# Throwaway TensorE products in two waits of a twelve-layer decoder kernel

## The edit

Twelve products of the identity with 512 columns of `hT` are put ahead of TensorE's wait for the scaled q and k, once the four q/k products have been copied out of their banks. In the selected layer one such product ends each step from the first that multiplies with values (s = 3) to the last before the first output product (s = 11). They write bank 7 and nothing reads them.

```diff
             @block.tensor
             def _(pe):
+                def keep_busy(count):
+
+                    for n in range(count):
+                        nc.tensor.matmul(k.ps[:, 7, :], k.ident[:], k.hT[:, 0, :], start=True, stop=True)
+
...
                     elif kind == "qkT":
                         if c == 0:
+                            copies(pe, L.nch * 2)
+                            keep_busy(12)
                             pe.wait_ge(k.sel_ready, TT)
...
                         i.then_inc(k.av_ready, 1)
+                        if L.selected and s < START[0]:
+                            keep_busy(1)
```

## What the kernel has to compute

```
h = (x - mu) / jnp.sqrt(var + EPS_LN) * ln_w + ln_b
qkv = h @ qkv_w.T + qkv_b
q = q / jnp.maximum(jnp.linalg.norm(q, axis=-1, keepdims=True), EPS_NORM)
k = k / jnp.maximum(jnp.linalg.norm(k, axis=-1, keepdims=True), EPS_NORM)
attn = jax.nn.softmax(jnp.einsum('bhqd,bhkd->bhqk', q, k) * scale, axis=-1)
out = jnp.einsum('bhqk,bhkd->bhqd', attn, v)
```

```
gate = jax.nn.sigmoid((token_inputs @ Wg)[..., 0])
_, idx = jax.lax.top_k(gate, C)
attn_in = jnp.take_along_axis(token_inputs, idx[..., None], axis=1)
scores = jnp.einsum('bqhd,bkhd->bhqk', q, k) / jnp.sqrt(jnp.float32(dh))
attn = jax.nn.softmax(scores, axis=-1)
o = jnp.einsum('bhqk,bkhd->bqhd', attn, v).reshape(B, C, D) @ Wo
```

## Where the time went without the edit

| what | before |
|---|---|
| time, median of 3 runs | 3463.23 us (3454.47 to 3468.37) |
| profiled execution: time, span | 3461.23 us, 3459.5 us |
| TensorE busy (products) | 3000.1 us, 87% of the span |
| VectorE, ScalarE, GpSimd busy | 1721.4 us, 1277.6 us, 915.2 us |
| mean granted TensorE clock | 0.899 |
| normed layer, 720 to 740 us: granted clock | 0.59 |
| normed layer, 820 to 840 us: granted clock | 0.50 |
| selected layer, 1420 to 1440 us: granted clock | 0.76 |
| selected layer, 1440 to 1460 us: granted clock | 0.50 |

### Its profile

How to read it: one execution, slowest core, us unless ns; L and a number is a source line. 1 busy time by engine, 2 the same in 40 slices (tenths; PEclk the granted TensorE clock), 3 DMA queues, 4 the chain that set the end, 5 groups by cost and what they waited for, 6 DMA issues and landing times. The chain is left out here.

```text
span 3459.5 us, 51997 instructions
## 1 busy us (share of the span) xinstructions
PE 3000.1 (87%) x19084; PEld 1781.7 (52%) x19084; DVE 1721.4 (50%) x4545; ACT 1277.6 (37%) x4364; POOL 915.2 (26%) x775
## 2 busy tenths in 40 slices
PE   7999878888899987879999999898999999944993
PEld 4555554444455554445555555654555555532662
DVE  6666664443545554557765555155444455550002
ACT  4555533222344543336655544100433444400110
POOL 3444411000223331115533333000221233323003
PEclk9899988676999996569999999998999999967997
DMA  1000010000000000010000000500000000041112
GB/s 51 2 7 23 7 66 1 0 0 0 27 7 6 3 16 1 0 47 2 2 7 32 7 7 1 219 0 24 1 1 1 1 7 15 7 194 63 54 56 85
DMA packets 19225, 90.82 MB, mean 26 GB/s; under 512 B 2286, under 2 KB 10701, under 8 KB 15552
## 3 DMA queue, kind: packets, MB, share of 16 engines
q1 hardware_dynamic: 15936, 80.41, 6.0%
q0 software_dynamic: 3072, 7.50, 0.7%
HBM read 74.12 MB, written 14.68 MB: 26 GB/s over the span
## 5 line engine op out<-in xcount | busy, mean ns | idle before, releaser
L565 POOL TENSOR_TENSOR Pb<-Pb,rs 128x256 f32<-128x256 f32 (+1 forms) x343 | 462.3, 1359 | 917.7 <-DVE rs L871 917.7
L867 DVE TENSOR_REDUCE nm<-ps 128x2 f32<-128x512 f32 x768 | 517.8, 675 | 190.9 <-PE ps L719 189.1
L600 ACT ACTIVATE Pb<-ps,nm 128x256 f32<-128x256 f32 (+1 forms) x1028 | 460.5, 458 | 337.2 <-DVE nm L867 270.2
L719 PE MATMUL ps<-work 64*128 64x256 f32 (+3 forms) x3072 | 415.1, 385 | 8.5 <-ACT work L576 4.1
L747 PE MATMUL ps<-PT,work 128*64 128x256 f32 (+3 forms) x3072 | 391.9, 374 | 25.5 <-ACT PT L609 16.1
L565 POOL TENSOR_TENSOR work<-work,rs 128x1024 f32<-128x1024 f32 (+2 forms) x169 | 228.6, 1363 | 410.0 <-DVE rs L871 410.0
L719 PEld LDWEIGHTS ps<-work 64*128 64x128 f32 (+1 forms) x3072 | 265.6, 188 | 110.0 <-issue 89.4
L625 PE MATMUL ps<-hT,arena 128*128 128x512 f32 x544 | 262.6, 628 | 41.6 <-ACT hT L528 38.6
L747 PEld LDWEIGHTS ps<-PT,work 128*64 128x64 f32 (+1 forms) x3072 | 181.5, 125 | 212.7 <-issue 102.9
L600 ACT ACTIVATE work<-ps,nm 128x256 f32<-128x256 f32 (+1 forms) x508 | 227.9, 458 | 149.6 <-DVE nm L867 116.4
L883 DVE COPY PT<-ps 128x512 f32<-128x512 f32 (+1 forms) x384 | 246.9, 643 | 30.9 <-PE ps L764 29.0
(11 more groups left out here) (292 smaller groups left out, 4185.6 us busy)
## 6 DMA issues: line engine op xcount, KB each, us to landing
work<-moe SPq DMA_DIRECT2D x10, 2048.0 KB, 27.5
arena<-moe SPq DMA_DIRECT2D x6, 2048.0 KB, 13.3
cT<-ctxT SPq DMA_DIRECT2D x16, 512.0 KB, 3.5
arena<-w SPq DMA_DIRECT2D x2, 3968.0 KB, 12.0
arena<-w SPq DMA_DIRECT2D x1, 4096.0 KB, 13.6
xb<-work SPq DMA_DIRECT2D x2, 2048.0 KB, 9.1
Pb<-xb SPq DMA_DIRECT2D x8, 512.0 KB, 4.8
arena<-w SPq DMA_DIRECT2D x1, 2048.0 KB, 7.9
```

The lines of the kernel that those rows point to most:

```text
L565: i = nc.gpsimd.tensor_tensor(x, x, inv.unsqueeze(3).to_broadcast(list(x.shape)), ALU.mult)
L600: nc.scalar.activation(P_of(g)[:, m, 0:keys], k.ps[:, 2 * (g % 2) + j, q * S:q * S + keys], ACT.Exp, bias=k.nm[:, g % 16, m:m + 1], accum_ ...
L719: i = nc.tensor.matmul(k.ps[:, 2 * (g % 2) + j, q * S:q * S + keys], QT[r, 2 * c + b if L.wide else c, a * S + q * P:a * S + (q + 1) * P], ...
L867: nc.vector.tensor_reduce(k.nm[:, g % 16, 2 * j:2 * j + 2], src, AX.X, ALU.max, negate=True).then_inc(k.negmax_ready, 1)
```

## Measured

About level: a run takes 0.41% more time than it did.

| what | before | after |
|---|---|---|
| median | 3466.39 us (10 runs) | 3476.95 us (10 runs) |
| ratio | | 1.0041, 95% interval 1.0023 to 1.0060 |
| profiled span | 3459.5 us | 3475.4 us |
| TensorE products recorded | 19084 | 19252 |
| mean granted clock, whole span | 0.899 | 0.918 |

The change makes the kernel 0.4% slower although TensorE's mean granted clock rises. The two places pull in opposite ways. The normed layer, from the first transposes of its inner norm to its last output product, took 361.8 us before (515.52 to 877.35 us of its span) and 351.5 us after (514.71 to 866.24). The selected layer, from the last product of the layer ahead to the first transposes of the one behind, took 248.8 us before (1285.46 to 1534.30) and 275.1 us after (1274.37 to 1549.50). That is -10.3 and +26.3 us; the rest of the span makes up the other tenths of a microsecond.

A forecast was written before the change was run, and what follows sets the result against it. TensorE was taken to bound the kernel whenever its granted clock is low. Gains of 40 us in the normed layer's loops and 13 in the selected layer led from 3466.39 to 3410 us, range 3355 to 3475.

The forecast's parts named there:

- the price of one filler: Both layers: one throwaway product was taken to cost 0.45 us at full clock and 0.89 us at half.
- the prediction's own sum for the selected layer: Selected layer: about twelve steps gain 0.71 us each, fillers return some 5 us; 3 to 4 us a pair, 13 in all.
- the denser steps: Selected layer: one product in each of steps 3 to 11 might bring the clock back; a step took 1.93 us, formerly 1.22.
- The prediction's worst case: Clock responds in neither place: selected layer loses 32 us, normed wait overruns 3.7 us a pair; 3510 us. Slower by over 0.5%: 0.22.
- what makes the loop slow: Normed layer: half rate follows TensorE's 9.17 us wait per pair; keeping the clock up in most of four loops counted 40 us.
- The direction of the normed part: Normed layer: twelve products in the preparation's wait were to make the four loops faster, counted as 40 us.
- the return of the clock under 512-column fillers: Selected layer: the clock, at 0.50 from shortly after the loop's start, might come back; about twelve steps gain 0.71 us each.
- the idea that a filler inside a wait costs nothing as long as it ends inside it: Normed layer's preparation: twelve products take about 5.35 us at full clock and fit in 7.0 us before TensorE's next real work.

## Afterwards

### Why the prediction was wrong

The prediction was 3410 us, faster by 1.5%; the kernel got slower by 0.4%.

**The main cause.** The loss is made in the selected layer: one throwaway product of 512 columns (a filler) in each of nine steps per pair costs more than the faster clock gives back. With that filler alone the kernel was slower by a factor of 1.0050 (1.0027 to 1.0073); with the normed layer's filler alone it was faster, 0.9969 (0.9957 to 0.9981). In the trace of the change the selected layer went from 248.8 to 275.1 us and the normed layer from 361.8 to 351.5 us. In 12 of the 36 steps with a filler the clock was still at half, and such a step took up to 3.93 us against 1.93 before; together these 12 cost about 23 us.

**The step that failed first: the price of one filler.** The prediction took sixteen recorded products of 512 columns in 7.13 us for sixteen products, and so 0.45 us for one at full clock and 0.89 at half. They are eight products: each float32 product stands twice in the trace, for the change adds (12 + 9) x 4 = 84 products and the trace has 168 records of them. One costs 0.88 us back to back and 1.05 us within a step at full clock, 2.0 us at half. With 1.05 us the prediction's own sum for the selected layer, twelve steps that gain 0.71 us against nine fillers, comes to a loss of about 1 us a pair instead of a gain of 3 to 4. The Trainium skill's page "FP8 and Floating Point Precision", in the section "TensorE Precision Notes", states that true FP32 takes four passes through the array; an estimate from that, if a pass takes one cycle a column, is 4 x 512 cycles at 2.4 GHz, 0.85 us, and the trace agrees with 0.88.

**What that did in the selected layer.** The prediction expected that the denser steps would bring the clock back and that a step would gain 0.71 us less a filler of about 0.5. The clock did come back, but after 2, 2, 1 and 7 fillers in the four pairs. Until then a step took up to 3.93 us, 2.0 more than before; the prediction's sum, some 5 us for nine fillers with twelve steps gaining, leaves no room for that. Once it is up, a step with the filler takes 2.18 us, still more than the 1.93 at half clock without one, and the faster steps behind the fillers return only 2.0 us a pair. An estimate from these figures: had the clock been up at all 36 fillers, the steps would have come out about even (36 x 0.25 = 9 us lost, 8 returned). The prediction's worst case here (the clock does not respond, +32 us) used the same wrong price and a wrong mechanism: the clock responded, and the time was lost anyway. Narrower fillers did not save it: with 128 and 256 columns the clock was at half at every filler of the trace and the kernel was slower by 0.8% and 1.4%.

**What it did in the normed layer.** The prediction let twelve products take 5.35 us and fit into the 7.0 us before the scaled q and k arrive. They take 10.5 us at full clock, and the transposes behind them start 3.6 us late in three pairs and 5.3 in the first. (The prediction's worst case has an overrun of 3.7 us, but from a half clock; that it fits is luck, for the price was wrong by the same factor of two.) With the selected layer left as it was and seven products in this wait, which in three of four pairs end 0.5 us ahead of VectorE, the kernel was faster than before by 0.8% (0.9922, 0.9909 to 0.9935) instead of 0.3%.

**The second step that failed: what makes the loop slow.** The prediction blamed TensorE's wait of 9.2 us for the slow loop behind it and took 40 us for the clock it would keep up. The four loops gained 18 us (207.7 to 189.4), and the preparations, with the late transposes, lost 8. The fillers did bring the transposes behind the wait to full clock: they went from 3.55 to 1.91 us. Yet in the change's trace the clock still fell to half about two microseconds after each of the four loops began, for 24 us in three of them. The trace before has this second fall too: there the clock was back at 720.1 us, a loop began at 721.1, and at 723.5 it fell again. What sets it is open. With seven products in the wait and one after each of the loop's first two score groups, none of the four traced loops fell and the normed layer took 314.2 us, against 361.8 before. That speaks for the loop's first steps, which are scores on 32 rows only, but loops with the same first steps and nothing added also stayed at full clock, one in the trace before and two with seven products alone. It rests on one traced execution per kernel, and the kernel's 0.9886 (0.9840 to 0.9932) is not clear of the 0.9922 with seven alone.

The Trainium skill's page "TensorE: Matmul & The Clock Gate", section "What's actually happening", says that the throttled clock is the default and that activity releases it. The trace before agrees in direction: the clock fell at 709.8 us, after TensorE's last product before the wait had ended at 707.6, and was up again at 720.1 us, while the transposes ran. The runs here also show it falling while TensorE is busy: after the change three loops that began at full clock were busy for 49.7 of 49.7 us at a mean granted clock of 0.76.

**What held.** The direction of the normed part, the return of the clock under 512-column fillers, and the idea that a filler inside a wait costs nothing as long as it ends inside it: with seven products the transposes again waited 0.5 us for VectorE in three of four pairs.

### What to carry to other kernels

Price a filler from a row of its own kind and count products in the source against records in the trace first; here float32 doubled the records and halved the estimate. A filler belongs into a wait that it does not outlast; in a loop that TensorE itself bounds, compare the step with the filler at full clock to the step without it at half clock, and count the steps until the clock is back, for the clock alone is no gain. After a clock fix, look where the clock falls next: with the clock kept up through the wait, the loops still fell two microseconds in.

### What the hardware showed beyond expectation

Busy by the profile does not mean that the clock is granted. In the selected layer's steps before the change TensorE was busy 19.48 of 20 us (1440 to 1460 us) at a granted clock of 0.50, and with fillers of 256 columns in nine steps a pair, 3.07 us a step, it still stayed at half; with 512 columns it came back in all eight pairs of two traces, after one to seven such steps. A product of 128 columns with the 128-column identity as weights cost a step 0.72 us at half clock and one of 256 columns 1.14 us: a quarter of the width cost over a third of the price of the widest, 2.0 us. And with more of the span at full clock (0.918 against 0.899) the kernel was slower.
